# The third attention's value products, made during the first layer and loaded per batch

**Profiler page.** The page is one execution under the profiler, slowest core; times in us unless marked ns, Lnnn a source line. Parts: engine busy times, 40 slices in busy tenths (PEclk is TensorE's granted clock), DMA queues, the critical chain, the costliest instruction groups (busy, mean ns, idle before and its releaser), DMA issues. The chain is left out here.

```text
span 1600.8 us, 31601 instructions
## 1 busy us (share of the span) xinstructions
PE 1386.6 (87%) x10662; PEld 1150.0 (72%) x10662; DVE 953.2 (60%) x2331; ACT 664.8 (42%) x1313; POOL 422.6 (26%) x578
## 2 busy tenths in 40 slices
PE   8999878889999994999999998999999997401588
PEld 5888645677799983788888887779999996400245
DVE  4888665666422225777777774832222265688887
ACT  3666453420344430333333334335555522430277
POOL 1000000012122210122221221246666633421141
PEclk9999999899799997999999998889999999755799
DMA  3000020673111107111111202012333344421001
GB/s 107 21 20 15 6 92 1 218 268 61 60 34 41 34 22 226 62 51 49 49 47 32 44 1 93 1 52 92 92 93 93 86 173 134 108 19 10 1 14 40
DMA packets 105328, 106.53 MB, mean 67 GB/s; under 512 B 36080, under 2 KB 92160, under 8 KB 105088
## 3 DMA queue, kind: packets, MB, share of 16 engines
q1 hardware_dynamic: 89312, 70.91, 14.6%
q0 software_dynamic: 11136, 28.93, 6.6%
q10 hardware_dynamic: 4768, 5.25, 1.1%
HBM read 83.19 MB, written 20.71 MB: 65 GB/s over the span
## 5 line engine op out<-in xcount | busy, mean ns | idle before, releaser
L3598 PEld LDWEIGHTS L2f_bank<-L2f_xT,L2f_w_tile 128*128 128x128 f32 x1264 | 154.5, 193 | 7.4 <-ACT L2f_xT L3662 3.4
L3598 PE MATMUL L2f_bank<-L2f_xT,L2f_w_tile 128*128 128x128 f32 x1264 | 155.2, 276 | 3.0 <-ACT L2f_xT L3662 3.0
L785 POOL TENSOR_TENSOR L2x_probs<-L2x_probs,L2x_inv_sum 128x512 f32<-128x512 f32 x64 | 66.3, 1057 | 268.4 <-DVE L2x_inv_sum L1062 268.4
L3712 DVE TENSOR_TENSOR L2f_hT<-L2f_gate_h,L2f_bank 128x256 f32<-128x256 f32 x79 | 33.3, 421 | 148.5 <-ACT L2f_gate_h L3669 148.5
L3521 POOL DMA_INDIRECT L2f_y_rows<-L2f_xn,L2f_put_row x79 | 78.2, 989 | 55.2 <-DVE L2f_xn L3728 51.6
L3656 ACT COPY L2f_w_tile<-L2f_w_up 128x1024 f32 x79 | 82.7, 1046 | 17.4 <-issue 17.4
L3513 POOL DMA_INDIRECT L2f_rows<-L2f_x_rows,L2f_take_row x79 | 77.0, 975 | 44.7 <-DVE L2f_take_row L3496 21.3
L3598 PEld LDWEIGHTS L1f_bank<-L1f_xT,L1f_w_tile 128*128 128x128 f32 x736 | 85.6, 192 | 1.1
L3598 PE MATMUL L1f_bank<-L1f_xT,L1f_w_tile 128*128 128x128 f32 x736 | 85.9, 275 | 0.0
L3615 PE MATMUL L1f_bank<-L1f_w_down,L1f_hT 128*128 x368 | 83.1, 379 | 0.0
L3615 PE MATMUL L2f_bank<-L2f_w_down,L2f_hT 128*128 x316 | 81.4, 380 | 0.1
(11 more groups left out here) (677 smaller groups left out, 3321.2 us busy)
## 6 DMA issues: line engine op xcount, KB each, us to landing
L1f_w_up<-in_L_ffn_w SPq DMA_DIRECT2D x16, 512.0 KB, 8.2
L1f_w_down<-in_L_ffn_w SPq DMA_DIRECT2D x16, 512.0 KB, 9.0
L2f_got<-L2f_y_rows SPq DMA_DIRECT2D x16, 512.0 KB, 4.4
L2f_w_up<-in_L_ffn_gate_w SPq DMA_DIRECT2D x16, 256.0 KB, 2.9
L2f_w_up<-in_L_ffn_up_w SPq DMA_DIRECT2D x16, 256.0 KB, 3.0
L2f_w_down<-in_L_ffn_down_w SPq DMA_DIRECT2D x16, 256.0 KB, 3.6
x<-in_x SPq DMA_DIRECT2D x4, 512.0 KB, 7.9
L0x_ctx<-in_ctx SPq DMA_DIRECT2D x16, 128.0 KB, 2.1
```

Source lines behind the costliest of these rows:

```text
L785: nc.gpsimd.tensor_tensor(probs[c][:, :, :], probs[c][:, :, :], inv_sum[:, c, :][:, :, None].to_broadcast([P, 4, P]), ALU.mult).then_inc(s ...
L3598: x = nc.tensor.matmul(products(j, m), w_tile[j][:, at:at + P], xT[j][:, k * P:(k + 1) * P], start=(k == 0), stop=(k == KT - 1))
L3712: nc.vector.tensor_tensor(hT[j][:, 0:F], gate_h[j][:, 0:F], bank[2 + j][:, F:2 * F], ALU.mult).then_inc(q["h"], 1)
```

**Starting point.**

| | us |
|---|---|
| time, median of 3 | 1601.33 |
| lowest, highest | 1598.24, 1602.2 |
| span of the profiled execution | 1600.8 |
| TensorE busy in it | 1386.6 (87%) |
| VectorE busy | 953.2 (60%) |
| ScalarE busy | 664.8 (42%) |
| first to last back product issued (line 1521) | 275.5 to 282.8 |
| first to last value product issued (line 829) | 637.6 to 961.1 |

**Task.**

```python
def _L2_xattn_ref(query, value, attention_mask, Wq, bq, Wk, bk, Wv, bv, Wo, bo):
    q = jnp.einsum('btd,dnh->btnh', query, Wq) + bq
    k = jnp.einsum('bsd,dnh->bsnh', value, Wk) + bk
    v = jnp.einsum('bsd,dnh->bsnh', value, Wv) + bv      # 16 heads of 64: 1024 columns
    scores = jnp.einsum('bsnh,btnh->bnts', k, q) * (1.0 / math.sqrt(float(H)))
    adder = (1.0 - attention_mask[:, None, :, :]) * -10000.0
    probs = jax.nn.softmax(scores + adder, axis=-1)
    ctx = jnp.einsum('bnts,bsnh->btnh', probs, v)
    return jnp.einsum('btnh,nhd->btd', ctx, Wo) + bo

x = x + jnp.tanh(g_xattn[0]) * _L0_xattn_ref(_layernorm(x), ctx_1024, ...)   # narrow_attention
x = x + jnp.tanh(g_ffn[0]) * _L0_ffn_ref(_layernorm(x), ...)                 # depth_routed_block
...
x = x + jnp.tanh(g_xattn[2]) * _L2_xattn_ref(_layernorm(x), ctx_1024, ...)   # wide_attention
```

**Modification.** The 32 value halves move from `wide_attention` to `depth_routed_block`. `narrow_attention` keeps each batch's transposed context: the sync queue copies it to a buffer of its own in SBUF, and ScalarE waits for that copy before it writes the next but one. In `depth_routed_block` 14 halves stand in the place of identity products, 6 follow the last down products and 12 stand among the 16 back products. ScalarE evicts 30 of them and VectorE two; each batch goes to DRAM as 512 KB. The back products use four banks instead of eight. `wide_attention` makes five fills a batch and loads the values.

```diff
+class ValuesAhead:
+    HALVES = 2; BUFS = 4; W = 1024
+    def make(self, u, dst, ks=range(KT)):
+        b, half = u // self.HALVES, u % self.HALVES
+        for k in ks:
+            t = self.core.nc.tensor.matmul(dst[:, :], self.ctxT[:, b, k * P:(k + 1) * P], self.half(self.w[:, k, :], half),
+                                           start=(k == 0), stop=(k == KT - 1))
+        return t
...
 def narrow_attention(core, values):
+            for k in range(KT):
+                sp.dma_start(values.w[:, k, :], ...wv...)
+            def keep(j, b):
+                sp.wait_ge(s["evicted"], b * NF + (T + 1))
+                sp.dma_start(values.ctxT[:, bass.ds(b, 1), :]..., xcT[j][:, KT:, :]...).then_inc(s[f"kept{j}"], 16)
                 load_inputs(j, b)
+                keep(j, b - 2)
...
                 if f == T:
+                    if not (isinstance(b, int) and b < 2):
+                        act.wait_ge(s[f"kept{j}"], loads(b - 2, j))
...
 def wide_attention(core, ahead, v_dram):
-    fills = ["T", "Q0", "K0", "Q1", "K1", "V0", "V1"]
+    fills = ["T", "Q0", "K0", "Q1", "K1"]
...
                 load_inputs(j, b)
+                sp.wait_ge(s["pv"], (b - 1) * 2)
+                load_values(j, b)
                 ahead.part(sp, b)
...
             def weighted(j, b, r):
                 if r == 0:
-                    evicted(pe, b, fills.index("V0"))
-                else:
-                    evicted(pe, b, fills.index("V1"))
+                    pe.wait_ge(s[f"v_in{j}"], loads(b, j))
...
                 transposed(b, 1)
                 if not last:
-                    for f in range(3, NF - 1):
+                    for f in range(3, NF):
                         front(1 - j, b + 1, f)
                 weighted(j, b, 1)
                 if not last:
                     scores(1 - j, b + 1, 1)
-                    front(1 - j, b + 1, NF - 1)
...
 def depth_routed_block(core, values):
-            stay_warm(core, bank[7], 11)
+            for u in range(6):
+                make_value(u)
-            stay_warm(core, bank[7], 2)
+            make_value(6)
-            stay_warm(core, bank[1], 2)
+            make_value(7)
+            make_value(8)
...
             scores(0)
+            values.make(2 * DVE_B, bank[4]).then_inc(v["made_dve"], 1)
-            stay_warm(core, bank[3], 2)
...
-            stay_warm(core, bank[4], 1)
+            values.make(2 * DVE_B + 1, bank[5]).then_inc(v["made_dve"], 1)
...
             weighted(1)
-            stay_warm(core, bank[3], 2)
+            make_value(9)
             project(1)
-            stay_warm(core, bank[3], 2)
+            make_value(10)
+            make_value(11, (0,))
             transpose_rows(hn)
+            make_value(11, (1,))
...
+            def tail_value(u):
+                after(pe, v["taken"], u - 3 if u >= TAIL + 4 else 0)
+                make_value(u)
+            first = 2 * DVE_B - (B - 4)
+            for u in range(TAIL, first):
+                tail_value(u)
             pe.wait_ge(t1["result"], G)
             for b in range(B):
-                after(pe, t1["updated"], b - 7)
+                after(pe, t1["updated"], b - 3)
                 nc.tensor.matmul(back_of(b), pickT[odd]..., result...).then_inc(t1["back"], 1)
+                if b < B - 4:
+                    tail_value(first + b)
-            pe.wait_ge(t1["updated"], B - 7)
-            stay_warm(core, bank[(B - 8) % 8], 4)
```

More of the change, by code:

```diff
@@ L284, in take_stats, with __init__, half, narrow_attention @@
     return core.nc.vector.bn_stats(cols(core.stats, b * 6, 6), cols(core.x, b * D, D))
-def narrow_attention(core):
+class ValuesAhead:
+    HALVES = 2
+    BUFS = 4
+    W = 1024
+    def __init__(self, core, v_dram, ctx):
+        self.core, self.dram = core, v_dram
+        sb = core.sbuf_in(ctx)
+        self.ctxT = sb("ahead_ctxT", [P, B, KT * P])
+        self.w = sb("ahead_wv", [P, KT, self.W])
+        self.rows = [sb(f"ahead_rows{j}", [P, self.W]) for j in range(self.BUFS)]
+        self.dve_rows = sb("ahead_dve_rows", [P, self.W])
+    def half(self, rows, half):
+        at = self.W // self.HALVES
+        return rows[:, half * at:(half + 1) * at]
+    def make(self, u, dst, ks=range(KT)):
[4 more added lines that the diff above has]
+        return t
+def narrow_attention(core, values):
     nc, ins = core.nc, core.ins
@@ L322, in narrow_attention @@
             "mask_add", "xn", "filled", "evicted", "scores", "maxed", "shifted", "exped", "pT", "pT_out", "pv",
-            "inv", "headsT", "projected", "updated", "passed", "gated_bias", "x_biased"])
+            "inv", "headsT", "projected", "updated", "passed", "gated_bias", "x_biased", "values_w", "kept0", "kept1"])
         prologue = Prologue(core)
@@ L342, in _ @@
                          ).then_inc(s["w_o"], 16)
+            for k in range(KT):
+                sp.dma_start(values.w[:, k, :], ins[L2_X["wv"]].rearrange("d n h -> d (n h)")[k * P:(k + 1) * P, :]
+                             ).then_inc(s["values_w"], 16)
+            def keep(j, b):
+                sp.wait_ge(s["evicted"], b * NF + (T + 1))
+                settle(sp, s["passed"])
+                sp.dma_start(values.ctxT[:, bass.ds(b, 1), :].rearrange("p a c -> p (a c)"),
+                             xcT[j][:, KT:, :].rearrange("p t c -> p (t c)")).then_inc(s[f"kept{j}"], 16)
             def body(j, b):
@@ L354, in _ @@
                     body(j, i * 2 + j)
+            for b in range(B - 2, B):
+                keep(b % 2, b)
+            sp.wait_ge(s["values_w"], 16 * KT)
+            for j in range(2):
+                sp.wait_ge(s[f"kept{j}"], 16 * B // 2)
         @block.gpsimd
@@ L676, with wide_attention @@
 L2_MASK = dict(compare=1.0, times=800.0, op=ALU.subtract, diag=100.0)
-def wide_attention(core, ahead):
+def wide_attention(core, ahead, v_dram):
     nc, ins = core.nc, core.ins
@@ L694, in wide_attention @@
         wk = sb(f"{tag}_wk", [P, KT, E])
-        wv = sb(f"{tag}_wv", [P, KT, E])
         wo = sb(f"{tag}_wo", [P, KTL, D])
@@ L721, in wide_attention @@
         s = core.sems_in(tag, NORM_SEMS + [
-            "w_q", "w_k", "w_v", "w_o", "biases", "ctx_in0", "ctx_in1", "mask_in0", "mask_in1", "mask_add", "xn",
+            "w_q", "w_k", "w_o", "biases", "ctx_in0", "ctx_in1", "mask_in0", "mask_in1", "v_in0", "v_in1", "mask_add", "xn",
             "filled", "evicted_act", "evicted_dve", "scores", "masked", "maxed", "shifted", "exped", "summed", "inv", "scaled",
@@ L749, in _, with load_values @@
                              allow_slow_non_contiguous=True).then_inc(s["biases"], 16)
-            for dst, name in ((wk, "wk"), (wv, "wv")):
-                for k in range(KT):
-                    sp.dma_start(dst[:, k, :], w2d(name)[k * P:(k + 1) * P, :]).then_inc(s["w_" + name[1]], 16)
+            for k in range(KT):
+                sp.dma_start(wk[:, k, :], w2d("wk")[k * P:(k + 1) * P, :]).then_inc(s["w_k"], 16)
+            def load_values(j, b):
+                sp.dma_start(v[j][:, :], one(v_dram, b)).then_inc(s[f"v_in{j}"], 16)
+            for b in range(2):
+                load_values(b, b)
             sp.dma_start(wo[:, :, :], ins[L2_X["wo"]].rearrange("n h d -> (n h) d").rearrange("(t p) d -> p t d", p=P)
@@ L826, in front @@
                 half = int(kind[1])
-                if kind[0] == "V":
+                w, of = (wq, 0) if kind[0] == "Q" else (wk, KT)
+                for i in range(4):
+                    t = 4 * half + i
                     for k in range(KT):
-                        last = nc.tensor.matmul(dst[:, :], xcT[j][:, KT + k, :], wv[:, k, half * 512:(half + 1) * 512],
-                                                start=(k == 0), stop=(k == KT - 1))
-                else:
[L832 to L837, removed]
+                        last = nc.tensor.matmul(dst[:, i * P:(i + 1) * P], w[:, k, t * P:(t + 1) * P],
+                                                xcT[j][:, of + k, :], start=(k == 0), stop=(k == KT - 1))
                 last.then_inc(s["filled"], 1)
@@ L927, in _ @@
                     pe.wait_ge(s["w_k"], 16 * KT)
-                if fills[f] == "V0":
-                    pe.wait_ge(s["w_v"], 16 * KT)
                 front(0, 0, f)
@@ L932, in _ @@
                     scores(0, 0, 0)
-                if fills[f] == "V0":
+                if fills[f] == "K1":
                     scores(0, 0, 1)
@@ L942, in take @@
                 src = front_bank[(j * NF + f) % 2]
-                kind = fills[f]
                 act.wait_ge(s["filled"], b * NF + f + 1)
[L946 to L953, removed]
+                nc.scalar.copy(xcT[j][:, :, :].rearrange("p t c -> p (t c)"), src[:, :]).then_inc(s["evicted_act"], 1)
             def exp(b, r, c):
@@ L990, in body @@
                     exp(b + 1, 0, 1)
-                    take(1 - j, b + 1, 5)
                 take_heads(j, b, 1)
-                if not last:
-                    take(1 - j, b + 1, 6)
```

(79 more changed lines are left out.)

**After the run.** Run time stayed within half a per cent, down by 0.42%.

| | before | after |
|---|---|---|
| time, median of 15 runs each | 1598.59 us | 1590.15 us |
| lowest, highest | 1592.85, 1604.82 | 1585.87, 1597.59 |
| ratio after to before | | 0.9958 (0.994 to 0.9975) |
| span of the profiled execution | 1600.8 us | 1595.8 us |
| TensorE busy in it | 1386.6 us | 1369.8 us |

What follows compares the result with a forecast made beforehand. TensorE was taken to limit the third attention, then the loop through VectorE and GpSimd at 18.7 us. A gain of 37 us less 26 us in the first layer made 11 us, so 1591 us, between 1578 and 1603.

Steps and rivals of the forecast that it cites:

- the third attention would not give back all of TensorE's work: Third attention: TensorE's own work falls to about 17.2 us a batch, but the period of about 21 us doesn't follow.
- the period would be 18.7 us, 2.2 less: Third attention: the batch period falls to 18.7 us, 2.2 us less in each of 15 periods, 33 us.
- The loop walked: Third attention: following the batch loop without the value products gives a period of 18.7 us.
- the way from the last K over two sums and GpSimd's scaling closes the loop: Third attention: next transposes need GpSimd's scaling, behind last K and two VectorE sums; the loop without value products takes 18.7 us.
- the first batch gives 3.6 us: Third attention: 3.6 us fall away in the first batch, beside 33 us in the 15 periods.
- the value halves in the places of identity products cost 1 us: First layer: nearly free; eight fit where TensorE waited anyway, the extra ones cost 1 us.
- the eighteen halves behind the last down product cost 25 us: First layer's second half, tail: eighteen not hidden, so the stage ends near 314 instead of 288.80, 25 us.
- 37 less 26, 11 us: Whole kernel: third attention gives 37 us, first layer costs 26 us, so 11 us faster.
- The rival in which the loop closes at 20 us (1610 us): Third attention: loop through VectorE and GpSimd closes at 20 us, giving back only 17 against 26; slower overall had 0.13.

**Why the prediction was right, and which of its sizes were not.**

**Outcome.** The change took 8.4 us off the medians of 15 runs (1598.59 to 1590.15 us, ratio 0.9958, interval 0.994 to 0.9975). The prediction said 1591 us, between 1578 and 1603. The main cause: TensorE, the limit of the third attention, got rid of 3.4 us of work a batch there and was paid 2.9 of them, and 18 of the 32 value halves moved were not hidden where they went. The third attention's stage shrank by 40.2 us in the profiled executions, and the first layer's second half grew by 33.2. With the third attention changed alone the stage shrank by 42.6 us; with the eighteen value halves behind the last down product left out, the first layer's second half fell from 128.4 to 98.0 us.

**That the third attention would not give back all of TensorE's work: right.** TensorE was busy 99.47 of 100 us there and a batch lost 3.4 us of its work (from a period of 21.17 us to 17.8, the period that it sets when both of the waits below are shortened). The period fell by 2.9 us, to 18.2; TensorE now waits 0.85 us a batch.

**That the period would be 18.7 us, 2.2 less: mis-sized.** It is 18.2, 2.9 less. The loop walked came out 0.5 us too long, and the period before was taken as 21 where it is 21.17; the subtraction itself gives 2.3 and not 2.2. (TensorE's own work, put at 17.2 us, does not enter the sum; it was busy 95.78 of 100 us, 17.5 us a batch, and 17.8 is the shortest period that it reached.) Nor do 15 batches run at the new pace, but 13. The transposes of the third batch and of the last, in the kernel before and in the changed one:

```profile
665.17 0.44 PE L818 MATMUL L2x_bank<-ident,L2x_xn 128*128 128x128 f32 x2 [0.52 <-DVE L2x_bo L1080]
...
940.42 0.38 PE L818 MATMUL L2x_bank<-ident,L2x_xn 128*128 128x128 f32 x2
```

```profile
701.68 0.44 PE L873 MATMUL L2x_bank<-ident,L2x_xn 128*128 128x128 f32 x2 [1.42 <-DVE L2x_bo L1112]
...
938.57 0.41 PE L873 MATMUL L2x_bank<-ident,L2x_xn 128*128 128x128 f32 x2 [0.80 <-issue]
```

Between them lie 275.25 and 236.89 us, so these 13 periods give 38.4 us, where 33 were forecast for 15. The rest of the last batch gives 2.6 us, and up to the third batch the changed kernel is 0.7 us behind: together the 40.2 us of the stage.

**That the way from the last K over two sums and GpSimd's scaling closes the loop: half right.** The sums are on it, but TensorE waited for the normalised rows of the next batch, which VectorE makes behind the same sums. Halving the scaling did not shorten the period. Moving the rows ahead of the sums took that wait away and left the stage at 320.9 us and the period at 18.4, now with waits of 0.40 and 0.27 us for the scalings. Doing both took the stage to 310.2 and the period to 17.8. Two ways ended within a few tenths of a microsecond of each other, and the forecast named the one that ended first. The Trainium skill, "SBUF — State Buffer", section "Who interferes with whom", says that VectorE and GpSimd share a pair of ports which one holds while the other is blocked, and that tensor_scalar can be such an operation: with both starting at 828.21 in the kernel with half the scaling, the rows took 0.76 us instead of 0.41, which agrees. In the changed kernel they start inside the two scalings (810.50, between 809.69 and 811.81) and take 0.41 us, so the cost hangs on where they meet, and that the ports are its cause was not tested by itself.

**That the first batch gives 3.6 us: not in the profiled execution.** There the second batch's transposes began 25.4 us into the stage, against 25.6 before. TensorE's granted clock was 0.50, its lower level, between 667.60 and 672.60, just where before it was 1.00. In the kernel without the eighteen value halves behind the last down product the clock was 1.00 at the same place, and these transposes began 22.5 us into the stage, 3.1 us earlier than before. The windows of the changed kernel and of that one, 15 us into the stage:

```profile
667.60:672.60 5.00, 4.22 (x27) 3.70 (x26) 1.86 (x3) 0.00 (x0) 0.00 (x0) 0.50 1.06 341
```

```profile
635.80:640.80 5.00, 4.88 (x48) 4.56 (x48) 3.71 (x6) 0.63 (x1) 0.00 (x0) 1.00 1.03 328
```

Ahead of it TensorE had stood waiting for weights from DRAM for 1.86 and 1.95 us; in the kernel before these two waits were 1.79 and 1.27 us. Of the six profiled kernels with the new code in the first layer three show such a fall 12 to 21 us into the stage, of the two with the old code none; that is too few to say whether the change brings it about. Even in the kernel without the eighteen halves the 3.1 us don't last: its third batch starts 1.3 us earlier than before (47.1 us into the stage against 48.4).

**That the value halves in the places of identity products cost 1 us: about right.** Up to the first down product the changed code took 73.7 to 73.9 us in every execution, the old code 69.8 and 72.8. So it is between 1 and 4 us, and two executions of the old code can't say more. The prediction let eight halves fit where TensorE waited anyway and gave the rest 1 us; fourteen stand there.

**That the eighteen halves behind the last down product cost 25 us: mis-sized, they cost 30.** The six halves ahead of the first back product cost 9.3 us against 8.8 forecast: of their 10.4 us they hid 1.1 and not 1.8. The twelve among the backs run at 2.54 us a pair where 2.17 was forecast, 30.5 us instead of 26. At each turn between the two kinds (a back product has 32 rows of weights, a value half 128) TensorE's weight loads stand idle first, 0.76 us ahead of a back product and 0.33 ahead of a value half, where between two loads of value halves it is 0.24. With the twelve in groups of four a pair takes 2.03 us and the stage is 6.0 us shorter.

**Why the sum held.** The forecast was 37 less 26, 11 us. The profiled executions show 40.2 less 33.2, and 2 us lost in stages that the change leaves alone or barely touches, 5.0 in all; the medians show 8.4. Both terms were larger than forecast, by 3 and by 7 us, and partly cancel. That the time came within 1 us of the forecast is luck: the errors of the two terms pull against each other, and the forecast started from 1601.33 us for the kernel before, where the 15 runs give 1598.59. The rival in which the loop closes at 20 us (1610 us) did not come about; the period is 18.2.

**What to carry to other kernels.**

Moving work off a saturated engine gives back only what the next limit leaves: here 2.9 of 3.4 us a batch, and two waits ended so close together that shortening either alone gave nothing, while both together took 0.4 us off each batch and 7 to 10 us off the stage. Work moved to another place is nearly free only where it takes the place of something or the engine waited anyway: fourteen of thirty-two halves stand so and cost 1 to 4 us, and the other eighteen cost 30 us, three quarters of the gain. Where two kinds of matmul alternate, try them in groups: four and four took 2.03 us a pair here, one and one 2.54.

**What the runs showed of the hardware that was not expected.**

- A round trip between back products (32 rows of weights, 256 columns) and value halves (128 rows, 512 columns) costs 0.68 us on TensorE at a granted clock of 1.00 (6.1 us for nine), though the two weight loads of a back product take 0.29 us together.
- A VectorE instruction of 0.41 us took 0.76 us when it started together with a GpSimd instruction of 0.61 us, and 0.41 us when it started 0.8 us after the first of two GpSimd instructions of 1.04 us; halving GpSimd's work made the batch 0.35 us longer.
- The scatter between runs goes with the granted clock: over 19 runs of the kernel before, times from 1594.84 to 1609.32 us stood beside mean clocks from 0.927 to 0.912.
